# A two-layer graph network: the fade of the running sums moves from POOL to VectorE

## What was changed

`fade_acc` leaves POOL's list of stages and enters VectorE's with the same lag of five chunks. There it stands in the midst of the four maxima (one for each head), which are split into two pairs for it. POOL's list keeps the gathers alone. Operands, buffers, semaphores and the order on all other engines stay as they were.

```diff
-                def fade_acc(it):
-                    s, last = it.slot(U1), it.prev().slot(U1)
-                    hold(pool, held, fade_ready, it.count())
-                    wait(pool, acc_ready, it, 1)
-                    pool.sem_inc(held, 1)
-                    pool.tensor_tensor(faded[it.slot(2)][:], acc[last][0:SEG], fade[s][:].rearrange(
-                        "s (h o) -> s h o", o=1).to_broadcast([SEG, HEADS, DK + 1]), ALU.mult).then_inc(faded_ready, 1)
-
-                run_chunks(pool, steps, ((5, fade_acc), (0, gather)), U1)
+                run_chunks(pool, steps, ((0, gather),), U1)
...
-                def maxima(it):
+                def maxima(heads):
+                    def f(it):
...
+                        for h in heads:
+                            dve.tensor_tensor_reduce(junk[k][:, h], score_p[:, :, h, :], far[it.slot(U1)][:], 1.0, -BIG,
+                                                     ALU.subtract, ALU.max, top[s][:, h:h + 1]).then_inc(top_ready, 1)
+                    return f
+
+                def fade_acc(it):
+                    s, last = it.slot(U1), it.prev().slot(U1)
+                    wait(dve, fade_ready, it)
+                    wait(dve, acc_ready, it, 1)
+                    dve.tensor_tensor(faded[it.slot(2)][:], acc[last][0:SEG], fade[s][:].rearrange(
+                        "s (h o) -> s h o", o=1).to_broadcast([SEG, HEADS, DK + 1]), ALU.mult).then_inc(faded_ready, 1)
...
-                run_chunks(dve, steps, ((2, q_times_k), (3, old_peak), (4, below_peak), (2, scores), (4, cap), (3, maxima),
+                run_chunks(dve, steps, ((2, q_times_k), (3, old_peak), (4, below_peak), (2, scores), (4, cap), (3, maxima((0, 1))), (5, fade_acc), (3, maxima((2, 3))),
                                         (2, score_rest), (4, weigh_last), (3, new_peak), (3, peak_drop)), U1)
```

More of the change, by code:

```diff
@@ L1708, in score_rest @@
                                       ALU.subtract).then_inc(rest_ready, 1)
-                def maxima(it):
[L1711 to L1722, removed]
+                def maxima(heads):
+                    def f(it):
+                        k, s = it.slot(2), it.slot(U1)
+                        if heads[0] == 0:
+                            wait(dve, spread_ready, it)
+                            dve.sem_inc(held, 1)
+                            wait(dve, far_ready, it)
+                            dve.sem_inc(held, 1)
+                            wait(dve, top_ready, it, 2, per=HEADS)
+                            dve.sem_inc(held, 1)
+                            wait(dve, peak_ready, it, U1)
+                            dve.sem_inc(held, 1)
+                        for h in heads:
[8 more added lines that the diff above has]
+                        "s (h o) -> s h o", o=1).to_broadcast([SEG, HEADS, DK + 1]), ALU.mult).then_inc(faded_ready, 1)
                 def old_peak(it):
```

## The computation

```python
att = (q[edge_dst] * key_e).sum(-1) * rel_pri[edge_type] / jnp.sqrt(jnp.float32(dk))
seg = edge_dst * r + edge_type
amax = jax.ops.segment_max(att, seg, num_segments=S)
ex = jnp.exp(att - amax[seg])
denom = jax.ops.segment_sum(ex, seg, num_segments=S)
w = ex / denom[seg]
hsum = jax.ops.segment_sum(w[:, :, None] * val_e, seg, num_segments=S)
```

## Baseline

| | |
|---|---|
| median of 3 runs | 4487.94 us (4487.69 to 4517.01) |
| profiled execution: its time, its span | 4495.8 us, 4494.0 us |
| busy, whole span: PE, DVE, ACT, POOL | 3700.3, 3148.9, 2701.9, 2370.9 us |
| mean granted TensorE clock | 0.895 of full |
| the second edge stage: first and last fade that the trace answer shows | 2346.0 to 4095.4 us |

### One profiled run, no edit

How to read it: one execution, slowest core, us unless ns; L and a number is a source line. 1 busy time by engine, 2 the same in 40 slices (tenths; PEclk the granted TensorE clock), 3 DMA queues, 4 the chain that set the end, 5 groups by cost and what they waited for, 6 DMA issues and landing times. The chain is left out here.

```text
span 4494.0 us, 107218 instructions
## 1 busy us (share of the span) xinstructions
PE 3700.3 (82%) x22829; PEld 2971.2 (66%) x22830; DVE 3148.9 (70%) x10199; ACT 2701.9 (60%) x8207; POOL 2370.9 (53%) x2549
## 2 busy tenths in 40 slices
PE   4957777777777777778868999999999999999897
PEld 3545555656655656556657777777777777777797
DVE  7756666666666666665547777777877778777675
ACT  3735554555555545544447777777777777777454
POOL 3644544444444544434445555555555555554576
PEclk8978888888888888879989999898998989998999
DMA  4976666666666666646667777777777777775664
GB/s 135 256 223 199 192 199 190 195 189 198 198 188 199 196 196 196 192 125 246 240 227 204 203 208 207 205 207 205 211 209 207 207 202 212 211 213 164 189 210 145
DMA packets 604965, 898.39 MB, mean 200 GB/s; under 512 B 208971, under 2 KB 418646, under 8 KB 604371
## 3 DMA queue, kind: packets, MB, share of 16 engines
q0 software_dynamic: 164240, 566.71, 41.8%
q1 hardware_dynamic: 440643, 330.78, 26.4%
HBM read 724.25 MB, written 175.28 MB: 200 GB/s over the span
## 5 line engine op out<-in xcount | busy, mean ns | idle before, releaser
L916 POOL DMA_INDIRECT kv<-kv_table,rec x832 | 826.7, 994 | 871.3 <-DVE msg L1053 586.8
L1598 POOL DMA_INDIRECT kv1c<-kv_table,rec x900 | 868.9, 965 | 305.7 <-issue 287.6
L954 ACT ACTIVATE gates<-gates_p 128x512 f32<-128x512 f32 x832 | 454.5, 595 | 701.3 <-remote 351.7
L1721 DVE CUSTOM_DVE_ANT_0 masked_scores<-score_p,far 126x384 f32<-126x384 f32 x1200 | 596.1, 552 | 66.8 <-DMA q_blk<-q_table 45.1
L1096 PE MATMUL qe_p<-q_blk,hotT 124*128 124x256 f32 x1664 | 299.3, 331 | 396.9 <-issue 140.2
L1643 ACT ACTIVATE wv<-kv1c,wv 128x64 f32<-128x64 f32 x2400 | 605.8, 335 | 17.7
L1823 PE MATMUL sum_p<-wv,hot 128*126 128x260 f32 x1800 | 559.7, 455 | 1.3 <-ACT acc L1667 0.6
L1096 PEld LDWEIGHTS qe_p<-q_blk,hotT 124*128 124x128 f32 x1664 | 253.1, 222 | 458.3 <-issue 294.7
L1779 PE MATMUL qe_p<-qrel,hotT 126*128 126x256 f32 x1800 | 490.6, 413 | 23.0 <-ACT hotT L1628 17.6
L1779 PEld LDWEIGHTS qe_p<-qrel,hotT 126*128 126x128 f32 x1800 | 385.9, 215 | 96.1 <-ACT hotT L1628 18.1
L1608 POOL TENSOR_TENSOR faded<-acc,fade 126x260 f32<-126x260 f32 x300 | 186.2, 621 | 495.3 <-ACT fade L1651 444.9
(11 more groups left out here) (291 smaller groups left out, 8088.7 us busy)
## 6 DMA issues: line engine op xcount, KB each, us to landing
key<-segment_keys SPq DMA_DIRECT2D x300, 192.0 KB
q_blk<-q_table SPq DMA_DIRECT2D x208, 256.5 KB
acc_table<-acc SPq DMA_DIRECT2D x300, 130.0 KB
qrel<-q_by_relation SPq DMA_DIRECT2D x300, 128.0 KB
feat<-in_edge_feat_t SPq DMA_DIRECT2D x208, 128.0 KB
agg_and_x_plus_h<-total SPq DMA_DIRECT2D x208, 128.0 KB
kv1c<-kv_table,rec POOLq DMA_INDIRECT x900
kv<-kv_table,rec POOLq DMA_INDIRECT x832
```

Source lines behind the costliest of these rows:

```text
L916: pool.indirect_dma_start(kv[it.slot(AHEAD)][:, t, :], None, c["kv0_d"], bass.IndirectOffsetOnAxis(ap=rec[k][:, t, 0:1].bitcast(I32), axis ...
L954: act.activation(gates[k][:, t, :], gates_p[t][:], ACT.Silu).then_inc(gates_ready, 1)
L1598: pool.indirect_dma_start(kv[k][:, t, :], None, c["kv1_d"], bass.IndirectOffsetOnAxis(ap=rec[k][:, t, 0:1].bitcast(I32), axis=0)).then_inc ...
L1721: dve.tensor_tensor_reduce(junk[k][:, h], score_p[:, :, h, :], far[it.slot(U1)][:], 1.0, -BIG, ALU.subtract, ALU.max, top[s][:, h:h + 1]). ...
```

## Timing with the edit

New time over old: 1.0616, so slower.

The changed kernel takes 4780.88 us (median of 10 runs, 4762.16 to 4801.52), the kernel before 4502.38 us in the same comparison (4487.69 to 4527.45). The ratio is 1.0616, with a 95% interval of 1.0588 to 1.0644: 6.2% slower. The prediction was 4520 us, with 4465 to 4585 us as its range.

The account below looks back on a forecast made before the run. It took VectorE and TensorE, taking turns in every chunk of the second edge stage, as the bound: 4487.94 + 44 (product on VectorE) - 12 (POOL's freed gathers) = 4520 us, 8 in 10 between 4465 and 4585.

Parts of the forecast that it names:

- VectorE and TensorE alternate in every chunk: Second edge stage: TensorE turns scores only after VectorE's maxima and score remainder; VectorE's next chunk needs what TensorE then makes.
- POOL's product itself was off that path: Second edge stage: TensorE never sat idle (0.0 us) before the matmul adding the faded sums, so POOL's product delayed nothing.
- POOL's 416.9 us of waiting for the fade factor: POOL's wait for ScalarE ahead of its product, read as a sign that the product is off the path.
- priced at 0.38 us: Product on VectorE, ahead of the score remainder: 0.38 us each, from a 419 ns neighbour less a little overlap.
- the 115 chunks in which TensorE already waited: TensorE's waits (78 + 37 times) where a later score remainder makes it late: 115 x 0.38 = 44 us of loss.
- the gain of 12 us for POOL's freedom: POOL's gathers no longer queue behind a wait for ScalarE, shortening VectorE's wait before queries times keys: 12 us of gain.
- run ahead as far as the six buffers allow: POOL's gathers, freed of the wait for ScalarE, were to run ahead up to six buffers; part of the 12 us gain.
- The rival named: VectorE's 64.1 us of waits before queries times keys are late gathers and vanish, giving 4468 us; no separate chance stated.

## Looking back

### Why the prediction was wrong

The main cause, outright: as long as POOL multiplied the old sums, it first waited in every chunk for ScalarE's fade factor, and that wait held its gathers back until TensorE had mostly done spreading the scores over the segments (the gathers began 2.29 us after the recorded end of a spreading, in the median). Without it, POOL issues the gathers as soon as VectorE's last weighing frees a buffer, which is just before the spreading (0.83 us before its recorded end). The completion of a spreading that ends under gathers reaches VectorE 2.03 us late (median of 239 chunks), against 0.14 us outside them in the kernel before. VectorE's maxima, and behind them TensorE's next work, wait for it: VectorE's idle time before the maxima rose from 66.8 to 484.8 us over the whole program, and a chunk from 6.04 to 7.04 us. With POOL's wait for the fade factor put back, and the product left on VectorE, the kernel took 4523.22 us, 0.5% over the kernel before instead of 6.2%. With the gathers held until the spreading was complete, it took 4533.71 us.

Point by point:

- That VectorE and TensorE alternate in every chunk, and that POOL's product itself was off that path, was right. But an engine off the path still set the time at which its gathers started. The prediction read POOL's 416.9 us of waiting for the fade factor as a burden to be lifted; it was what kept the gathers out of the way.
- The product on VectorE was priced at 0.38 us, paid in the 115 chunks in which TensorE already waited: 44 us. The rows named for the 0.38 do not show the overlap that it allows for; in the trace the neighbour at 419 ns was followed by the next instruction after 0.33 us (3005.69 to 3006.02 us). The product takes 427 ns there, and made on VectorE in addition to POOL's it cost 29 us (4522.57 against 4493.7 us). That size is about right while the gathers keep their old place; that the cost falls in those 115 chunks no run shows. With the gathers free the product costs more: with it left out as well, the changed kernel took 4702.44 us, 78 us less (between two comparisons).
- The step that failed is the gain of 12 us for POOL's freedom, a term taken to be positive or nil. It was a loss of some 250 us: 4780.88 us as changed, 4523.22 us with the wait back, a difference of 258 us between two comparisons. The prediction let the gathers "run ahead as far as the six buffers allow" and did not ask where in a chunk that limit would put them: it ties each set of gathers to VectorE's last weighing, ahead of the next spreading.
- The rival named, that freed gathers would end VectorE's 64.1 us of waits before the product of queries and keys, came true in part: those waits fell to 27.6 us. It was beside the point, since the same freedom made 418 us of new waits before the maxima.
- The prediction has no term for a wait of TensorE for the faded sums, before which it had never sat idle (0.0 us). It now stood idle 189.4 us there, 182.8 us of them put down to the product. With POOL's wait back it was 70.2 us, 1.6 us of them put down to the product, so this wait followed from the late maxima, between which the product stands.
- Without any product, and with the gathers free, the kernel took 4702.44 us. So removing work from POOL costs 4.6% with nothing added elsewhere (that kernel leaves out the rescaling of the sums); this is the plainest form of the result.

What the trace says of the mechanism: the recorded end of a matmul is not the time at which its completion is seen. The Trainium skill says the same on its page "Perfetto Trace Analysis", under "Tensor Engine Instruction (MATMUL, LD_WEIGHTS)": the end in the profile is worked out from the instruction's size, and the semaphore moves when PSUM has acknowledged the data. The trace agrees: in one chunk of the changed kernel the record of the spreading ends at 3019.48 us and the semaphore moved at 3022.26 us. Completions after the late one came in order behind it; in a chunk whose spreading was seen at 3006.75 us, the queries' matmul, with a recorded end at 3006.14 us, was seen at 3006.92 us. The Trainium skill's page "TensorE: Matmul & The Clock Gate" has matmuls finish strictly in order (Part 3, "The mechanism"), and the trace agrees with these 0.17 us.

What stays open is why gathers in flight hold back this completion. In the kernel before, the updates of the 94 spreadings that ended inside gathers came about 1.0 us after the end of the last gather. In the changed kernel the spreading ends earlier in the set of three gathers, and 235 of 239 updates came in five narrow groups, in the median 1.34, 2.09, 2.83, 3.56 and 4.35 us after the start of the first gather; only the last group, 86 of them, lies about 1 us after the end of the gathers. Fixed places like these tie the delay to the gathers more closely than the mere overlap does.

It is not a property of the spreading alone, nor of every completion. In the kernel before, the adding of the faded sums was seen within 0.03 us in 57 of 58 recorded chunks in which it ended inside gathers; with the gathers held until the spreading was complete, the turning of the scores was seen 1.41 us late in the median of 148 such chunks. No kernel measured here took the gathers' issue apart from their transfers, or changed the form of the spreading (12 matmuls of 32 rows).

### What to carry to other kernels

Before taking work or a wait off an engine that issues transfers, ask which wait will hold the transfers next, and at what point of the loop that releases them: idle time on such an engine can be the spacing that keeps its transfers away from a sensitive step. When a loss is far larger than the moved work, look at which group's idle time grew, set the recorded end of the producer beside the start of its consumer, and test the timing alone by a wait put back. A releaser's name can be that of an earlier use of the same semaphore, so read it beside the waits in the code.

### What the runs showed of the hardware

A completion of TensorE can be seen 2 us and more after the recorded end of its matmul (2.03 us in the median of 239 chunks, 3.41 us in one at 3003.34 us), while POOL issues indirect gathers; outside of them it was seen 0.14 us after it in the median of 175 chunks of the kernel before. In the same stretches SyncE was slow as well: simple register moves, 0.03 us in the median of the stage, took about 0.71 us in 8% of the cases in both kernels (137 and 145 moves over 0.5 us). In the changed kernel all 145 ended between 1.26 and 4.31 us after the start of a set's first gather, in five groups at nearly the places where the late completions were seen.

TensorE's granted clock, which the trace has at 1.0 or 0.5 of full (2.4 or 1.2 GHz), averaged 0.87 to 0.89 in the 300 us stretches of the stage after, and 0.91 to 0.93 before. What of the loss passed through the clock was not separated; TensorE's 22829 matmuls were busy 3858.9 us after, against 3700.3 us before.
